# Attention block: ACT normalises the softmax tiles, and its copies for PE move ahead of the exponentials

### What does this kernel compute?

```python
xn = group_norm(x, gn_gamma, gn_beta)            # 32 groups, eps 1e-6
q = conv1x1(xn, wq, bq).reshape(B, C, H * W)
k = conv1x1(xn, wk, bk).reshape(B, C, H * W)
v = conv1x1(xn, wv, bv).reshape(B, C, H * W)
energy = jnp.einsum('bci,bcj->bij', q, k) * C ** (-0.5)
attn = jax.nn.softmax(energy, axis=-1)
out = jnp.einsum('bij,bcj->bci', attn, v).reshape(B, C, H, W)
return conv1x1(out, wp, bp) + x
```

### Which lines change?

ACT executes the scaling of a tile of `prob` by `row_inv` as an activation (Copy with a scale per partition), in place of DVE's `tensor_scalar`. DVE keeps the reciprocal and does not wait for it any more; its transpose still waits for `s_scaled`, which ACT now raises. In ACT's order the copy of S1+S2 (`copy_s12`) stands ahead of the even tile's exponential in each pair's step instead of behind it. The scaling of an even tile stands behind the split of an earlier tile and ahead of the odd tile's exponential; that of an odd tile stands in the next step, behind `copy_s1`.

```diff
--- before.py
+++ after.py
@@ -576,6 +576,11 @@
                                      bias=neg_shift[:, n % 2:n % 2 + 1],
                                      accum_out=row_sum[:, n % 2:n % 2 + 1]).then_inc(s_exp, 1)
 
+            def normalise(b, n):
+                act.wait_ge(s_inv, NT * b + n + 1)
+                nc.scalar.activation(prob[:, n % 2, :], prob[:, n % 2, :], ACT.Copy,
+                                     scale=row_inv[:, n % 2:n % 2 + 1]).then_inc(s_scaled, 1)
+
             def split_pt(b, n):
                 act.wait_ge(s_fetch, 16 * (NT * b + n + 1))
                 act.wait_ge(s_prod[4], PAIRS * b + 2 * (n // HT) + 2)
@@ -607,20 +612,26 @@
                 for p in range(1, PAIRS):
                     copy_s125(b, p - 1)
                     copy_s1(b, p)
+                    if p >= 2:
+                        normalise(b, 2 * p - 3)
                     if p >= 3:
                         split_pt(b, 2 * p - 5)
+                    copy_s12(b, p)
                     exponent(b, 2 * p - 2)
-                    copy_s12(b, p)
                     if p >= 2:
                         split_pt(b, 2 * p - 4)
+                    normalise(b, 2 * p - 2)
                     exponent(b, 2 * p - 1)
                 copy_s125(b, PAIRS - 1)
+                normalise(b, 5)
                 split_v(b, 0)
                 split_pt(b, 3)
                 exponent(b, NT - 2)
                 split_v(b, 1)
+                normalise(b, NT - 2)
                 split_pt(b, 4)
                 exponent(b, NT - 1)
+                normalise(b, NT - 1)
                 split_v(b, 2)
                 split_pt(b, 5)
                 split_v(b, 3)
@@ -838,12 +849,8 @@
                                                op1=ALU.subtract, reverse1=True).then_inc(s_shift, 1)
 
             def inverse(b, n):
-
                 dve.wait_ge(s_exp, NT * b + n + 1)
                 nc.vector.reciprocal(row_inv[:, n % 2:n % 2 + 1], row_sum[:, n % 2:n % 2 + 1]).then_inc(s_inv, 1)
-                dve.wait_ge(s_inv, NT * b + n + 1)
-                nc.vector.tensor_scalar(prob[:, n % 2, :], prob[:, n % 2, :], row_inv[:, n % 2:n % 2 + 1], None,
-                                        ALU.mult).then_inc(s_scaled, 1)
 
             def transpose_blocks(b, n):
                 if not (at_start(b) and n == 0):
```

### Where does the old version spend its time?

How to read it: one execution, slowest core, us unless ns; L and a number is a source line. 1 busy time by engine, 2 the same in 40 slices (tenths; PEclk the granted TensorE clock), 3 DMA queues, 4 the chain that set the end, 5 groups by cost and what they waited for, 6 DMA issues and landing times.

```text
span 2094.1 us, 26612 instructions
## 1 busy us (share of the span) xinstructions
PE 2051.1 (98%) x8906; PEld 1673.8 (80%) x8906; DVE 1573.0 (75%) x2790; ACT 770.4 (37%) x1161; POOL 20.2 (1%) x41
## 2 busy tenths in 40 slices
PE   8899999999999999999999999999999999999999
PEld 5778777887878878788887878878788787888877
DVE  7886777868769587786877878687696877868772
ACT  2433424334243343424434243342433434244340
POOL 0000000000000000000000000000000000000000
PEclk9999999999999999999999999999999999999999
DMA  3252533415334262433524334153342523325143
GB/s 121 91 166 66 146 102 104 150 61 170 111 92 128 71 183 87 120 100 101 166 75 145 98 108 146 66 170 111 90 130 71 173 99 114 106 92 174 36 133 109
DMA packets 173449, 239.99 MB, mean 115 GB/s; under 512 B 15664, under 2 KB 146736, under 8 KB 173360
## 3 DMA queue, kind: packets, MB, share of 16 engines
q1 hardware_dynamic: 171968, 236.00, 36.1%
q10 hardware_dynamic: 1392, 3.15, 0.4%
HBM read 138.42 MB, written 100.66 MB: 114 GB/s over the span
## 4 chain that ended last, share of the span: by engine, by line
PE 74%; DVE 9%; DMA 7%; SPq 3%; issue 2%; ACT 1%; ACTq 0%; DVEq 0%
PE ps L358 25%; PE ps L360 25%; PE ps L359 25%; DMA scratch<-blocks_out 7%; DVE blocks_out L852 4%; SPq L265 3%; DVE prob L845 1%; DVE ps L827 1%; DVE bn L674 1%; DVE tv_lo L863 1%; DVE max_part L817 0%; DVE up_lo L858 0%; ACT res L562 0%; DVE neg_shift L836 0%; DVE row_inv L843 0%
## 5 line engine op out<-in xcount | busy, mean ns | idle before, releaser
L358 PE MATMUL ps<-up_hi,tv_hi 128*128 128x512 f32 x1024 | 399.1, 390 | 2.1 <-DVE tv_lo L863 2.1
L359 PE MATMUL ps<-up_lo,tv_hi 128*128 128x512 f32 x1024 | 398.4, 389 | 0.0
L360 PE MATMUL ps<-up_hi,tv_lo 128*128 128x512 f32 x1024 | 398.4, 389 | 0.0
L575 ACT ACTIVATE prob<-ps,neg_shift 128x1024 f32<-128x1024 f32 x128 | 142.9, 1117 | 276.2 <-DVE neg_shift L836 276.2
L852 DVE STREAM_TRANSPOSE blocks_out<-prob 128x1024 f32<-128x1024 f32 x128 | 159.4, 1246 | 99.8 <-DMA scratch<-blocks_out 95.9
L358 PE MATMUL ps<-tv_hi,up_hi 128*128 128x512 f32 x512 | 203.7, 398 | 24.8 <-ACT res L562 24.5
L358 PEld LDWEIGHTS ps<-up_hi,tv_hi 128*128 128x128 f32 x1024 | 192.2, 188 | 44.3 <-DVE tv_lo L863 4.4
L360 PEld LDWEIGHTS ps<-up_hi,tv_lo 128*128 128x128 f32 x1024 | 192.2, 188 | 39.9
L359 PEld LDWEIGHTS ps<-up_lo,tv_hi 128*128 128x128 f32 x1024 | 192.2, 188 | 39.6
L358 PE MATMUL ps<-x_hi,g_hi 128*128 128x512 f32 x512 | 200.3, 391 | 5.5 <-DVE x_lo L720 5.5
L601 ACT ACTIVATE tv_hi<-x_in 128x512 fp32r<-128x512 f32 x120 | 75.3, 633 | 353.1 <-DVE x_in L729 197.7
(11 more groups left out here) (117 smaller groups left out, 3118.7 us busy)
## 6 DMA issues: line engine op xcount, KB each, us to landing
scratch<-blocks_out SPq DMA_DIRECT2D x512, 128.0 KB, 2.9
blocks_in<-scratch SPq DMA_DIRECT2D x128, 512.0 KB, 3.4
x_in<-x SPq DMA_DIRECT2D x62, 512.0 KB, 5.7
res<-x SPq DMA_DIRECT2D x64, 256.0 KB, 3.8
blocks_in<-x SPq DMA_DIRECT2D x64, 256.0 KB, 3.9
out<-res SPq DMA_DIRECT2D x64, 256.0 KB, 2.8
out<-blocks_in SPq DMA_DIRECT2D x64, 256.0 KB, 2.9
w_k<-wk ACTq DMA_DIRECT2D x4, 256.0 KB, 4.4
```

The source lines that it names most:

```text
L358: nc.tensor.matmul(acc, left_hi, right_hi, start=start, stop=False, skip_group_check=adds)
L359: nc.tensor.matmul(acc, left_hi, right_lo, start=False, stop=False, skip_group_check=adds)
L360: return nc.tensor.matmul(acc, left_lo, right_hi, start=False, stop=stop, skip_group_check=adds)
L575: nc.scalar.activation(prob[:, n % 2, :], ps[:, at:at + 2, :].rearrange("p a i -> p (a i)"), ACT.Exp, bias=neg_shift[:, n % 2:n % 2 + 1], ...
```

### How long did it take before?

| what | value |
|---|---|
| median of 3 runs | 2093.94 us (2093.8 to 2095.47) |
| profiled execution, its own time | 2095.88 us |
| span of the profiled execution | 2094.1 us |
| PE busy | 2051.1 us (98%) |
| DVE busy | 1573.0 us (75%) |
| ACT busy | 770.4 us (37%) |
| granted clock of TensorE | 0.997 |
| transposes L852: idle before them, for the spill | 95.9 us of 99.8 us |

### What was expected?

TensorE was taken to bound the kernel, so only its waits could be won. Per image -1.5 + 2.0 + 0.8 = +1.3 us, times 16 = 21 us slower, gave 2115 us, range 2074 to 2140 us.

### Faster or slower?

Slower: a run takes 0.54% more time than it did.

The changed kernel takes 2105.84 us (median of 4 runs, 2104.62 to 2107.58) against 2093.87 us (4 runs): ratio 1.0054, interval 1.0041 to 1.0066. It is slower by 12.0 us, 0.75 us for each of the 16 images.

The account below looks back on a forecast made before the run.

Parts of the forecast that it names:

- TensorE's wait of 24.5 us for the copy of S1+S2: ACT's copy into res (L562), behind an exponential, costs up to 1.5 us twice an image; moved ahead, it should arrive in time.
- up to 26.6 us: Most that can be won on TensorE: 24.5 us for the S1+S2 copy and 2.1 us for V^T's low parts.
- the first transpose comes about 0.6 us later: Start of an image: ACT's scaling, estimated at 1.06 us against DVE's 0.75 us, plus two hand-overs, delays it about 0.6 us.
- later even tiles come 1.2 us later: ACT's scaling also stands behind an earlier tile's split, which waits for its fetch: about 1.2 us later.
- the last transpose 2 us: End of an image: the last transpose put 2 us later, the delay not being recovered between spills 5.5 us apart.
- two new waits of about 1 us an image: ACT's copy of S1+S2+S5 comes some 2 us later, so TensorE waits anew, about 1 us each, eating the win.
- the sum -1.5 + 2.0 + 0.8 = +1.3 us an image: Forecast loss per image on TensorE, times 16 = 21 us; the terms are not labelled in the prediction.
- TensorE waiting 1.3 us more at the end: End of an image, slack under a microsecond: with the last transpose 2 us later, TensorE waits some 1.3 us more.
- The strongest way to the other side: Early fetches, cheaper hand-overs, ACT's copies ahead of TensorE, DVE's tail eased: the 24.5 us go, 2072 us; chance of faster 0.24.
- the theory of the tail: Follow-up theory: the chain from row maximum to V^T's last low part sets image length; copies first, DVE normalising: 2084 to 2090 us.

### Why was the prediction right in its direction and too large in its size?

The forecast was 2115 us in a range of 2074 to 2140 us, slower; 2105.84 us were measured. It expected a loss of 21 us and the loss was 12.0 us.

The main cause: the scaling of a tile takes ACT 1150 ns where it took DVE 754 ns, and on the even tiles this stands in the chain that sets the length of an image: row maximum, exponential, scaling, transpose and spill of the tiles, and then DVE's work up to the low part of V^T's last tile, for which TensorE waits. In the third to the fifteenth image that part was ready 0.74 us later in the mean, at 53.24 us for 52.50 us, counted from a row maximum early in the image. Before, it had 0.13 us to spare in the mean; 0.74 - 0.13 = 0.61 us is lost, and by 0.61 us an image grew (127.91 for 127.30 us). From its end to the same row maximum of the next image it took 74.64 to 74.70 us in each of these images of the changed kernel, and as much in the other kernels tried that keep DVE's work at the end of the image as it was; where two chunks of statistics were moved out of it, 75.07 to 76.04 us. For 16 images 0.61 us are 9.8 us, beside 8.4 us between the two profiled executions and 12.0 us between the medians.

One image, read row by row, shows where the delay arises. Its first transpose came 0.40 us later, the difference of the two durations, and the longer scaling is exposed again at tiles 4 and 6, 1.2 us in all. In the mean it is less: the transposes of tiles 3 and 5, which wait for the spill, came 0.13 and 0.29 us sooner after the one ahead of them than before; why, no run shows. TensorE's wait for that part, in the timeline of the same image after:

```profile
1037.91 0.50 PE L358 MATMUL ps<-up_hi,tv_hi 128*128 128x512 f32 x1 [0.81 <-DVE tv_lo L870]
```

Two runs show the duration to be the cause. With DVE scaling the even tiles in four pieces, 1.14 us together, and nothing moved to ACT, the kernel took 2105.8 us, and the low part was ready at 53.31 us. With ACT scaling only half the columns of the even tiles, 720 ns, and all orders as in the changed kernel, it took 2089.16 us, and the low part was ready at 52.28 us.

On the durations: ACT takes 1150 ns for 1024 columns and 720 ns for 512: by the Trainium skill (ScalarE: Activation LUTs, section "What ACT_TABLE_LOAD costs") an activation takes 186 ns and 0.833 ns per element, and some 93 ns more for a per-partition operand, from which I estimate 1132 ns for 1024 columns and 706 ns for 512; the trace agrees, with 1150 and 720 ns. DVE's 754 ns stand beside 1204 ns for an operation of the same size with two tensor inputs (L858): the Trainium skill (VectorE: DVE Perf Modes, section "The perf-mode tier table (the rule you actually need)") puts fp32 `tensor_scalar` in SBUF at twice the rate of `tensor_tensor`. The traces agree that it is clearly shorter, with 754 for 1204 ns.

Point by point:

- That TensorE's wait of 24.5 us for the copy of S1+S2 would vanish: right. That this was worth up to 26.6 us: wrong as the kernel stood. With the copies moved ahead of the exponentials and DVE still normalising the kernel took 2092.73 us, ratio 0.9992 with 1 inside its interval, since 19.5 us of waiting for V^T's low part took the place of the copy's wait. Only with two chunks of the next image's statistics moved behind V^T's last split as well did the time fall, to 2063.74 us; that is 30.1 us, so 26.6 us, read from the waits of the matmuls, was no upper bound either.
- That the first transpose comes about 0.6 us later, by the longer scaling and two hand-overs: the delay was there, the size was off. It came 0.40 us later, all of it duration; the two hand-overs cost nothing more. DVE had waited on a semaphore for its own reciprocal before, and from the reciprocal's start to the scaling's start it is 0.19 us on either engine.
- That later even tiles come 1.2 us later, because ACT's scaling stands behind the split of an earlier tile, and the last transpose 2 us: mis-sized. In the mean of thirteen images the transposes of tiles 2, 4 and 6 came 0.50, 0.63 and 0.73 us later and the last one 0.74 us. At tile 2 of the image read, ACT did stand behind the split (its scaling started 0.81 us after the reciprocal), but most of that delay fell into time in which the transpose would have waited for the spill anyway.
- That two new waits of about 1 us an image for the copy of S1+S2+S5 eat the win: that wait appeared once an image (16 times, at most 0.7 us), and a shorter one for the exponential (15 times). The last of these copies came 1.05 us later in the image read, not 2. They ate no win, since the end of the image set its length.
- The size went wrong in the sum -1.5 + 2.0 + 0.8 = +1.3 us an image, at the delay of the end. The prediction has the last transpose 2 us later and TensorE waiting 1.3 us more at the end; the 0.8 us is not worked out, but it is what is left of 1.3 us if the copy's win and the two new waits have already made TensorE 0.5 us later. Read so, the sum is the delay of the end alone, 2 us less some 0.7 us to spare. Measured were 0.74 us less 0.13 us. That both were too large, by 1.3 and by 0.6 us, and partly cancel, is luck.
- Read instead as waits that add up one by one, the sum would be -1.5 + 2.0 + 1.3 = +1.8 us, and the runs contradict it: with the copies put back in their old order and ACT normalising, TensorE waited 31.2 us for the copy and 2.5 us for V^T's low part, where the changed kernel has none and 14.0 us, and the time was 2106.73 us, as slow as the changed kernel's.
- The strongest way to the other side, 2072 us, assumed that DVE's end of the image is eased by the scalings it no longer does. DVE was busy 93 us less and spent that time waiting, 88.3 us of it for ACT's scaling.

With the two chunks of statistics moved behind V^T's last split and ACT normalising, the kernel took 2085.14 us: 20.7 us of the changed kernel's time hung on the end of the image. That is 21.4 us above the same with DVE normalising, so TensorE's waits for ACT's copy and exponential were real and would bind next.

### What carries over to other kernels?

Work moved to an idle engine makes the kernel slower if it takes longer there and stands in the chain that releases the busy engine; the busy share of the engine relieved says nothing about that. Before a wait of the bounding engine is booked as a gain, look for its next wait in the same stage and how much that one has to spare: here 0.13 us an image in the mean, so that removing 1.5 us of waiting an image moved the time by one microsecond in all. Read the time to spare from many images: one image showed 0.6 us. Waits of one stage cannot be forecast one by one and added; the chain that ends last sets the length.

### What did the runs show of the hardware?

A wait moved to one place can cost clock as well. With the copies first alone, TensorE's waits gathered at the end of an image, and in the first two images the granted clock fell to its lower level of 1.2 GHz behind them. From the windows of that run (busy us of each engine, then PEclk, DMA share, GB/s):

```profile
260.00:265.00 5.00, 5.00 (x24) 4.13 (x23) 5.00 (x8) 2.52 (x4) 0.00 (x0) 1.00 0.77 256
265.00:270.00 5.00, 2.34 (x8) 1.32 (x7) 4.65 (x8) 1.06 (x1) 0.00 (x0) 0.86 0.33 105
270.00:275.00 5.00, 5.00 (x14) 3.83 (x13) 3.86 (x18) 0.00 (x0) 1.21 (x2) 0.50 0.43 132
275.00:280.00 5.00, 5.00 (x23) 4.09 (x22) 4.51 (x7) 4.04 (x4) 0.00 (x0) 0.96 0.50 162
```

TensorE issued 8 matmuls from 265 to 270 us (24 in the stretch before), then 14 at a mean clock of 0.50. The shortfall of clock here is 5 x (0.14 + 0.50 + 0.04) = 3.4 us, at most what it cost, as TensorE stood still in part of that time. The image before has the same at its end:

```profile
135.00:140.00 5.00, 3.35 (x12) 2.13 (x11) 4.73 (x8) 1.06 (x1) 0.00 (x0) 0.89 0.30 108
140.00:145.00 5.00, 5.00 (x19) 4.05 (x18) 3.81 (x19) 0.00 (x0) 1.21 (x2) 0.77 0.59 169
```

with 5 x (0.11 + 0.23) = 1.7 us. In the kernel before, the windows 120 to 145 us and 260 to 280 us show 1.00 throughout, with 16 matmuls from 265 to 270 us. Together the first two images took 261.1 us with the copies first and 257.3 us before: 3.9 us lost, while the later ones became shorter. Without this the profiled execution, 2094.94 us, would by my estimate have taken 2091 us, just above the 2084 to 2090 us of the theory of the tail. That is one execution; in the ten of this kernel the mean granted clock was 0.994 to 0.997 (0.996 to 0.998 before), and the fastest, 2089.87 us, had 0.997. The Trainium skill (TensorE: Matmul & The Clock Gate, Part 1) says that the gate follows how busy the engine has been of late; the falls right behind the waits agree.
